# Down projections two rounds behind, and the first batch's opening rearranged, in a fused attention and mixture-of-experts layer

## The chip, the cores and the metric

The kernel runs on the 8 cores of one Trainium2 chip. Each core computes two of the 16 sequences ("batches" 0 and 1 below) with no exchange between cores. The metric is the device time of the slowest core in microseconds, median over runs. Engines: TensorE (PE), VectorE (DVE), ScalarE (ACT), GpSimd (POOL) and SyncE (SP, which only issues DMAs).

## The reference, cut to what matters

```python
x  = tokens                                   # (16, 512, 256)
xn = layernorm(x)
# attention: 16 heads, 16-wide queries and keys, 64-wide values
q, k, v = l2norm(queries), l2norm(keys), l2norm(values)
attn = square(relu(q @ k.T))                  # 512 x 512 per head
att  = tanh_norm(attn @ v) * tanh(silu(gates))
y1   = att_by_token @ Wout
# experts: 16 routed (top 4, inside the best 2 of 4 groups) and 2 shared, 128 wide
h  = silu(xn @ gate_w.T) * (xn @ up_w.T)      # per expert
y2 = sum over experts of combine[e] * (h @ down_w.T)
out = x + y1 + y2
```

Nothing in it depends on the order of a sequence's tokens, so they may be dealt over the partitions in any way that is also used for writing back.

## The kernel before, in words

All five engines run programs written out by hand; semaphores alone tie them together. Each float32 matrix is split into a high and a low float16 half (`x_h`, `x_l`), and a product is three float16 matmuls (`products`, L1518; `by_tokens`, L1646 to L1648).

**Opening (0 to about 44 us).** SP loads tokens, `raw_wa` (weights of queries and keys, then of values), the experts in six loads of three, later the gates' weights and the output weights. DVE does the layer norm, and finds a power of two for each group of weights (`scales`); with it ACT writes the high halves (`high_wa`, `high_chunk`) and DVE the low ones (`low_wa`, `low_chunk`). A chunk is one expert. PE projects queries and keys (`queries_keys`), then values (`project_values`). Queries and keys go through DRAM (`keep_qk`, `load_qk`) to come back as `qt` and `kt` with 64 rows per head of a pair: each half (high, low) stands there twice ("twins"). `value_sums` sums squares of values per head (a reduction on DVE), `value_scales` turns them into `vn_y`, and POOL multiplies the values by it (`unit_v`). `route` is a chain of 32 small DVE steps, each waiting for the one before, which ends in `mix`, the combine weights; PE turns them (`combine_rows`), ACT copies them to `rows_sb` (`combine_copy`), and SP spreads them over the partitions (`keep_combine`, `load_combine`). `braid` issues two chains' steps in turn; `some` takes a few steps of one.

**Rounds.** Then come, per batch, 16 rounds i = 0 to 15, with 18 experts (0 and 1 shared) and 32 score steps s (one step is a pair of heads by 128 keys). In a round PE does: `gate_up` "g" of expert i into the bank `wk`; `down` of expert i - 1; in some rounds a projection for the next batch (`queries_keys`, `project_values`) or turned tokens; `gate_up` "u" of expert i, again into `wk`; `values` of steps 2i - 2 and 2i - 1; `scores` of steps 2i and 2i + 1. ACT does `relu` 2i - 2, `silu` i, `relu` 2i - 1, other work (`square_late`, `high_chunk`, `square_heads`), and `hidden_hi` i. DVE squares the relu'd scores (`square`; in batch 0 ACT squares those of odd s, `square_scores`), weighs (`weigh`), and multiplies (`hidden`, which writes `hf`). POOL writes the low half `hl` from `hf` and `hh`. `down(n)` waits for `h_hi` and `h_lo`:

```python
                pe.wait_ge(h_hi, upto(b, EA, n + 1))
                pe.wait_ge(h_lo, upto(b, EA, n + 1))
```

`hf`, `hh` and `hl` have two buffers each. In batch 0 the low halves of the chunks and three reductions `largest_gate_up` (LATE_MAXIMA_AT) are done by DVE between rounds 0 and 15, and ACT squares late weights (`square_experts`, `square_gates`, `square_wo`) in rounds 1 to 3.

**Tail.** The gates of the heads, the last downs and the output projection (`output`); `finish` adds into `y_sb`, and SP stores it.

Of the kernel before, what the change touches and what calls it, by code (L numbers as in the profile page):

```python
# [84 lines left out]
LATE_MAXIMA_AT = {1: (3, 4), 2: (5,)}  # L85
# [4 lines left out]
EARLY_TOPS_AFTER = 3, 4  # L90
EXTRA_AT = (8, 10, 12, 14)
# [11 lines left out]
NC_ = 4  # L103
RSQRT_STEPS = 1 + 3 * len(RSQRT_ROUNDS)
# [34 lines left out]
def build_layer(nc, x, wa, w_exp, w_out, w_router, bias, ident, head_sel, row_table, tri, out):  # L139
    with ExitStack() as ctx:  # L140
# [58 lines left out]
        SPLIT_BEFORE = 2  # L199
# [17 lines left out]
        rows_sb, mix = sb("rows_sb", [P, P]), sb("mix", [P, NB, ROWS])  # L217
# [21 lines left out]
        hh, hl = sb("hh", [P, 2, T], F16), sb("hl", [P, 2, T], F16)  # L239
# [11 lines left out]
        an_a, an_y, an_t = sb("an_a", [P, 2, P]), sb("an_y", [P, P]), sb("an_t", [P, P])  # L251
# [71 lines left out]
        def squared_by_act(b, s):  # L323

            return b == 0 and s % 2 == 1

        def squares_by_dve(b, s):

            return 2 * sum(not squared_by_act(c, n) for c in range(b + 1) for n in range(s + 1 if c == b else STEPS))

# [71 lines left out]
        def _(sp):  # L402
            def load_x(b):
# [3 lines left out]
                sp.dma_start(x_sb[:, :, :], pick(x, b).rearrange("(k p) d -> p k d", p=P)).then_inc(x_loaded, 16)  # L407
# [1510 lines left out]
```

## Time and profile before

| | us |
|---|---|
| median of 3 runs | 370.84 (370.25 to 389.44) |
| profiled execution, its own time | 370.22 |
| its span, slowest core (core 3) | 368.4 |
| spans of all cores | 361.3 to 368.4 |
| PE busy | 331.4 (90%) |
| DVE busy | 268.7 (73%) |
| ACT busy | 242.4 (66%) |
| POOL busy | 69.0 (19%) |

The span is from the first to the last instruction; 1.8 us of the execution lie outside it. The two batches are not alike: PE is busy for all but a few us from 180 us on, and has its idle time and a lowered granted clock before 93 us, in the opening and in rounds 0 to 4 of batch 0.

### The profile page before, as it was taken

The page shows a single profiled execution, that of the slowest core. Times are in us where ns is not written, and L with a number is a line of the kernel's source. Part 1 is how long each engine was busy: PE and PEld are TensorE (multiplying, and loading weights), DVE is VectorE, ACT ScalarE, POOL GpSimd, SP SyncE. Part 2 cuts the span into 40 slices and gives each one's busy share as a digit, 9 for nine tenths or more (in the row PEclk, how much of TensorE's full clock was granted, in tenths as well). Part 3 has the DMA queues.
Part 4 walks back from the last instruction along what each step waited for, and adds up shares of the span by engine and source line. Part 5 has one row for each costly group of instructions (what it writes and reads, how often), then busy time and mean ns, then how long its engine had stood idle before and what let it go on. Part 6 is the DMA issues. An engine that isn't in the chain of part 4 may idle for free.

```text
span 368.4 us, 5855 instructions; the slowest of 8 cores (361.3 to 368.4 us)
## 1 busy us (share of the span) xinstructions
PE 331.4 (90%) x1956; PEld 163.2 (44%) x1956; DVE 268.7 (73%) x539; ACT 242.4 (66%) x365; POOL 69.0 (19%) x58
## 2 busy tenths in 40 slices
PE   0799857778999889897999999999999999999996
PEld 0645322234455335342444684444433443434485
DVE  1767899966687988797567994556665886665994
ACT  1778755696889796959876935565645545645781
POOL 0024033101213521111113001112116412113100
PEclk9999987896999999999999999999999999999999
DMA  6967894910002063100028341001104001103031
GB/s 173 288 224 181 277 318 132 306 34 28 30 29 87 0 202 100 42 30 29 6 73 274 81 150 57 3 34 53 30 28 115 29 30 57 31 3 116 2 116 57
DMA packets 18781, 35.52 MB, mean 96 GB/s; under 512 B 2880, under 2 KB 10432, under 8 KB 17344
## 3 DMA queue, kind: packets, MB, share of 16 engines
q1 hardware_dynamic: 18752, 35.15, 31.0%
q8 instruction: 16, 0.26, 0.3%
q14 instruction: 13, 0.11, 0.1%
HBM read 29.77 MB, written 5.37 MB: 95 GB/s over the span
## 4 chain that ended last, share of the span: by engine, by line
issue 48%; PE 31%; POOL 12%; DVE 4%; DMA 2%; ACT 2%; SPq 0%; POOLq 0%; DVEq 0%
PE sim_pair L1518 8%; POOL hl L1489 7%; PE wk L1518 7%; POOL v_sb L1482 5%; PE av L1622 4%; PE acc L1646 3%; PE acc L1648 2%; PE acc L1647 2%; DMA id<-ident 2%; PE sim_pair L1600 1%; ACT wa_h L1280 1%; PE acc L1518 1%; PE acc L1703 1%; PE sim_pair L1630 1%; DVE wa_l L899 1%
## 5 line engine op out<-in xcount | busy, mean ns | idle before, releaser
L750 DVE TENSOR_TENSOR ring<-ring 128x1024 f32<-128x1024 f32 x48 | 61.9, 1290 | 42.7 <-ACT ring L1311 42.6
L1489 POOL TENSOR_TENSOR hl<-hf,hh 128x512 f16<-128x512 f32 x36 | 44.9, 1247 | 248.4 <-ACT hh L1333 248.4
L1311 ACT ACTIVATE ring<-sim_pair 128x1024 f32<-128x1024 f32 x64 | 65.0, 1016 | 11.3 <-PE sim_pair L1600 5.9
L1518 PE MATMUL wk<-xh,slots 128*128 128x512 f16 x260 | 68.8, 388 | 0.9 <-DVE slots L890 0.6
L1622 PE MATMUL av<-ring,v_sb 128*64 128x512 f32 x256 | 64.9, 628 | 4.6 <-DVE ring L750 4.6
L1333 ACT ACTIVATE hh<-hf 128x512 f16<-128x512 f32 x36 | 22.6, 627 | 51.0 <-DVE hf L769 51.0
L1646 PE MATMUL acc<-slots,hh 128*128 128x256 f16 x144 | 40.0, 278 | 11.0 <-POOL hl L1489 6.9
L1648 PE MATMUL acc<-slots,hl 128*128 128x256 f16 x144 | 40.2, 279 | 0.0
L1647 PE MATMUL acc<-slots,hh 128*128 128x256 f16 x144 | 40.1, 278 | 0.0
L1518 PE MATMUL wk<-xl,slots 128*128 128x512 f16 x130 | 39.3, 384 | 0.0
L1518 PEld LDWEIGHTS wk<-xh,slots 128*128 128x128 f16 x260 | 23.2, 99 | 33.6 <-issue 12.6
L769 DVE SCALAR_TENSOR_TENSOR hf<-wk,up_scale,sg 128x512 f32<-128x512 f32 x31 | 23.2, 749 | 18.3 <-issue 8.5
L1622 PEld LDWEIGHTS av<-ring,v_sb 128*64 128x64 f32 x256 | 15.8, 138 | 33.0 <-issue 22.9
L1324 ACT ACTIVATE sg<-wk,inv_m 128x512 f32<-128x512 f32 x34 | 23.4, 688 | 10.4 <-PE wk L1518 9.9
L758 DVE TENSOR_TENSOR sg<-sg,comb 128x512 f32<-128x512 f32 x32 | 22.7, 711 | 3.3 <-ACT sg L1324 3.3
L1646 PEld LDWEIGHTS acc<-slots,hh 128*128 128x128 f16 x144 | 14.2, 99 | 21.8 <-issue 18.4
L1600 PE MATMUL sim_pair<-qt,kt 64*128 64x512 f16 x128 | 20.3, 391 | 2.4 <-DMA kt<-qk_rows 1.4
L1518 PEld LDWEIGHTS wk<-xl,slots 128*128 128x128 f16 x130 | 12.9, 99 | 16.0 <-issue 1.1
L887 DVE SCALAR_TENSOR_TENSOR slots<-slots,scale 128x512 f16<-128x512 f32 x18 | 14.8, 820 | 6.8 <-ACT slots L1298 6.7
L890 DVE SCALAR_TENSOR_TENSOR slots<-slots,scale 128x256 f16<-128x256 f32 (+2 forms) x21 | 18.4, 878 | 1.6 <-ACT slots L1298 1.6
L1482 POOL TENSOR_TENSOR v_sb<-v_sb,vn_y 128x512 f32<-128x512 f32 x12 | 18.1, 1532 | 1.4 <-DVE vn_y L672 1.4
L1296 ACT ACTIVATE slots<-slots,scale 128x512 f16<-128x512 f32 x18 | 12.9, 717 | 8.1 <-DVE slots L890 6.3
(282 smaller groups left out, 563.4 us busy)
## 6 DMA issues: line engine op xcount, KB each, us to landing
comb<-comb_rows SPq DMA_DIRECT2D x32, 256.0 KB, 3.3
slots<-w_exp SPq DMA_DIRECT2D x6, 1152.0 KB, 14.7
comb<-head_rows SPq DMA_DIRECT2D x28, 128.0 KB, 3.1
qk_rows<-qk_st SPq DMA_DIRECT2D x12, 256.0 KB, 2.9
raw_wa<-wa SPq DMA_DIRECT2D x2, 1024.0 KB, 10.8
qt<-qk_rows SPq DMA_DIRECT2D x2, 1024.0 KB, 7.6
kt<-qk_rows SPq DMA_DIRECT2D x2, 1024.0 KB, 8.7
x_sb<-x SPq DMA_DIRECT2D x2, 512.0 KB, 10.9
```

The source lines that it names most:

```text
L750: tt(tiles, tiles, tiles, ALU.mult).then_inc(square_done, 2)
L769: v.scalar_tensor_tensor(out=hf[:, e % 2, :], in0=up[:, :], scalar=up_scale[:, part_of(e):part_of(e) + 1], in1=sg[:, e % 2, :], op0=ALU.mu ...
L1311: a(ring[:, 2 * s % NR_:2 * s % NR_ + 2, :], sim_pair[s % 2][:, :, :], ACT.Relu).then_inc(relu_done, 2)
L1324: a(sg[:, e % 2, :], g[:, :], ACT.Silu, scale=inv_m[:, part_of(e):part_of(e) + 1]).then_inc(silu_done, 1)
L1482: tt(blk, blk, vn_y[:, k, half * 8:half * 8 + 8].unsqueeze(2).to_broadcast([P, 8, DV]), ALU.mult).then_inc(vn_done, 1)
L1489: tt(hl[:, n % 2, :], hf[:, n % 2, :], hh[:, n % 2, :], ALU.subtract).then_inc(h_lo, 1)
L1518: ins = mm(dst, w[k], xx[k], start=first and i == 0, stop=last and i == n - 1)
L1600: ins = mm(sim[(2 * s + half) % 4][:, :], kt[rows, pair, j * P:(j + 1) * P], qt[rows, pair, :], start=True, stop=True)
L1622: ins = mm(av[64 * half:64 * half + 64, :], v_sb[:, j, h * DV:(h + 1) * DV], ring[:, (2 * s + half) % NR_, :], start=(j == 0), stop=(j == ...
L1646: mm(bank, high[:, rows], w_high, start=begins, stop=False, skip_group_check=True)
L1647: mm(bank, high[:, rows], w_low, start=False, stop=False, skip_group_check=True)
L1648: return mm(bank, low[:, rows], w_high, start=False, stop=ends, skip_group_check=True)
```

## The change

1. **Down projections two rounds behind.** `DOWN_LAG = 2`: `down(i - 2)` follows the gate of round i, no down stands in round 1, and expert 15's goes into the tail between gate and up of expert 17. `hh` and `hl` get a third buffer; `hf` keeps two.
2. **VectorE's opening.** The values' low weights are made in two halves, and PE waits for the second half only before the value projections of the second half of the heads. `value_sums` 0 and 1 stand where the first 9 routing steps stood; the routing starts after `low_chunk(0)`; `value_scales(0, 0)` runs before `hidden(0)`, and the rest of the routing after it, alone. `query_scales(0)` moves to round 3, one `largest_gate_up` from round 1 to 2, one from 2 to 3. ACT also squares step 0.
3. **Queries and keys written once.** `keep_qk` writes 256 KB once instead of twice; `load_qk` reads it twice, with four DMAs for `qt` and six for `kt` instead of one each, half by half.
4. **4 KB packets.** Tokens are dealt as 4 consecutive tokens per partition, so a partition's tokens are one run of 4 KB in DRAM for `x_sb`, `y_sb` and the output (before: four runs of 1 KB).
5. `rows_sb`, `an_y` and `an_t` are put into `xf`, with one more wait (`combine_kept`, in `turned`).

```diff
-LATE_MAXIMA_AT = {1: (3, 4), 2: (5,)}
+LATE_MAXIMA_AT = {1: (3,), 2: (4,), 3: (5,)}
+QUERY_SCALES_AT = 3
+NH_ = 3
+QK_LOADS = 16 * 2 * (2 + 3)
+DOWN_LAG = 2
-        SPLIT_BEFORE = 2
+        SPLIT_BEFORE = 3
...
         def squared_by_act(b, s):
-            return b == 0 and s % 2 == 1
+            return b == 0 and (s == 0 or s % 2 == 1)
...
-                sp.dma_start(x_sb[:, :, :], pick(x, b).rearrange("(k p) d -> p k d", p=P)).then_inc(x_loaded, 16)
+                sp.dma_start(x_sb[:, :, :], pick(x, b).rearrange("(p k) d -> p k d", k=NB)).then_inc(x_loaded, 16)
...
             def keep_qk(b, n):
                 sp.wait_ge(qk_lo, upto(b, NQ, n + 1))
-                kind, half = n // 2, n % 2
-                for twin in range(2):
-                    parts = (slice(2 * twin, 2 * twin + 2), slice(twin, 4, 2))[kind]
-                    sp.dma_start(qk_rows[kind][half, parts, :, :].rearrange("c p t -> p c t"),
-                                 stage(b, n)).then_inc(qk_kept[n], 16)
+                sp.dma_start(qk_rows[n // 2][n % 2].rearrange("c p t -> p c t"), stage(b, n)).then_inc(qk_kept[n], 16)
             def load_qk(b, kind):
-                for n in range(2 * kind, 2 * kind + 2):
-                    sp.wait_ge(qk_kept[n], upto(b, 32, 32))
-                sp.dma_start((qt, kt)[kind][:, :, :],
-                             qk_rows[kind].rearrange("a j (d m) t -> (a j d) m t", m=NP_)).then_inc(qk_loaded, 16)
+                for half in range(2):
+                    sp.wait_ge(qk_kept[2 * kind + half], upto(b, 16, 16))
+                    rows = [qk_rows[kind][half, c].rearrange("(d m) t -> d m t", m=NP_) for c in range(2)]
+                    both = qk_rows[kind][half].rearrange("c (d m) t -> (c d) m t", m=NP_)
+                    at = 64 * half
+                    sp.dma_start((qt, kt)[kind][at:at + 32, :, :], both).then_inc(qk_loaded, 16)
+                    if kind:
+                        sp.dma_start(kt[at + 32:at + 48, :, :], rows[1]).then_inc(qk_loaded, 16)
+                        sp.dma_start(kt[at + 48:at + 64, :, :], rows[0]).then_inc(qk_loaded, 16)
+                    else:
+                        sp.dma_start(qt[at + 32:at + 64, :, :], both).then_inc(qk_loaded, 16)
...
-            for n in range(NQ):
-                keep_qk(0, n)
             for kind in range(2):
+                for half in range(2):
+                    keep_qk(0, 2 * kind + half)
                 load_qk(0, kind)
...
             some(maxima, 2)
             rest(maxima)
-            dve.wait_ge(small_loaded, SMALL)
-            some(routing, 2)
+            value_sums(0, 0)
             row_maxima(2, 3, side)
-            some(routing, 3)
-            braid(scales(GU[0], 2, 3, side), some_of(routing, 4))
+            value_sums(0, 1)
+            rest(scales(GU[0], 2, 3, side))
             for n in range(NQ):
                 qk_lengths(0, n)
+            key_scales(0)
+            value_sums(0, 2)
             low_chunk(0)
-            key_scales(0)
-            value_sums(0, 0)
+            dve.wait_ge(small_loaded, SMALL)
             braid(constants(0), some_of(routing, 6))
-            query_scales(0)
-            value_sums(0, 1)
-            value_sums(0, 2)
+            value_sums(0, 3)
+            braid(value_scales(0, 0), some_of(routing, VN_STEPS))
             low_chunk(1)
-            value_sums(0, 3)
-            some(routing, 6)
...
                     if b == 0 and i == 0:
-                        braid(value_scales(0, 0), routing)
+                        rest(routing)
+                    if b == 0 and i == QUERY_SCALES_AT:
+                        and_light(query_scales(0))
...
-            high_wa(VAL)
+            for half in range(2):
+                high_wa(VAL, value_cols(half))
...
                         relu(b, 2 * i - 2)
+                        if squared_by_act(b, 2 * i - 2):
+                            square_scores(b, 2 * i - 2)
...
                     gate_up(b, "g", i, wk)
-                    if i:
-                        down(b, i - 1)
+                    if i >= DOWN_LAG:
+                        down(b, i - DOWN_LAG)
...
                 gate_up(b, "g", E, turns[0])
-                down(b, E - 1)
+                down(b, E - 2)
...
                 gate_up(b, "g", E + 1, turns[2])
+                down(b, E - 1)
                 gate_up(b, "u", E + 1, turns[3])
```

What moves on the engines, by their programs. PE, batch 0, rounds 0 to 2, before: after the scores of round 0, gate of expert 1 (`wk`), and at once the down of expert 0 (`acc`), whose three rows come four times.

```order
L1600 MATMUL sim_pair<-qt,kt 128x512 x4
L1518 MATMUL wk<-xh,slots 128x512 x4
L1518 MATMUL wk<-xl,slots 128x512 x2
L1646 MATMUL acc<-slots,hh 128x256
L1647 MATMUL acc<-slots,hh 128x256
L1648 MATMUL acc<-slots,hl 128x256
```

The same place now: gate and up of expert 1, the turned combine weights, and the first `values`.

```order
L1618 MATMUL sim_pair<-qt,kt 128x512 x4
L1536 MATMUL wk<-xh,slots 128x512 x4
L1536 MATMUL wk<-xl,slots 128x512 x2
L1536 MATMUL wk<-xh,slots 128x512 x4
L1536 MATMUL wk<-xl,slots 128x512 x2
L1577 MATMUL av<-id,mix 128x128
L1640 MATMUL av<-ring,v_sb 64x512 x4
```

The down of expert 0 now comes behind the gate of expert 2.

DVE, around the first `hidden` (`hf`), before: routing steps up to the first running sum `pre` ahead of it, and the values' scales (`vn_`) braided with the routing behind it.

```order
L724 COPY sc_b<-pre 128x64
L725 TENSOR_REDUCE cnt<-more 128x4
L728 TENSOR_TENSOR pre<-pre 128x4x16
L769 SCALAR_TENSOR_TENSOR hf<-av,up_scale,sg 128x512
L670 TENSOR_SCALAR vn_a<-vn_a,eps_v 128x4x8
L728 TENSOR_TENSOR pre<-pre 128x4x16
L571 TENSOR_SCALAR vn_y<-vn_a 128x4x8
```

Now: the values' scales end and the second chunk's low half (`slots`) stands ahead of `hf`, and 17 of the 32 routing steps stand behind it.

```order
L688 TENSOR_TENSOR vn_y<-vn_y,kn_a 128x4x8
L730 TENSOR_SCALAR sc_m<-sc_m 128x64
L903 SCALAR_TENSOR_TENSOR slots<-slots,scale 128x512
L906 SCALAR_TENSOR_TENSOR slots<-slots,scale 128x256
L785 SCALAR_TENSOR_TENSOR hf<-av,up_scale,sg 128x512
L733 MEMSET pre 128x4x8 x2
L735 MAX top<-sc_m 128x8 x4
L738 TENSOR_TENSOR more<-sc_m,top 128x64
```

So the scales moved ahead of `hf`, and the memsets, the maxima and the seven steps after them moved behind it.

SP, opening, before: eight writes, then one load each for `qt` and `kt`.

```order
L457 DMA qk_rows<-qk_st 128x2x512 x4
L457 DMA qk_rows<-hh 128x2x512 x2
L457 DMA qk_rows<-hl 128x2x512 x2
L464 DMA qt<-qk_rows 128x4096
L464 DMA kt<-qk_rows 128x4096
```

Now: four writes, and ten loads of 16 or 32 partitions; those of `qt` stand ahead of the writes of the keys.

```order
L467 DMA qk_rows<-qk_st 128x2x512 x2
L476 DMA qt<-qk_rows 32x4096
L481 DMA qt<-qk_rows 32x4096
L476 DMA qt<-qk_rows 32x4096
L481 DMA qt<-qk_rows 32x4096
L467 DMA qk_rows<-hh 128x2x512
L467 DMA qk_rows<-hl 128x2x512
L476 DMA kt<-qk_rows 32x4096
L478 DMA kt<-qk_rows 16x4096
L479 DMA kt<-qk_rows 16x4096
```

Each write and load of the keys now has four DMAs of `qt` ahead of it in SP's queue.

## Rows read from the trace of the kernel before

**Rows 1.** Stretches: busy PE, PEld, DVE, ACT, POOL; PE clock; DMA share; GB/s.
```profile
4.00:6.00 2.00, 0.00 (x0) 0.00 (x0) 0.00 (x0) 0.00 (x0) 0.00 (x0) 1.00 0.80 160
12.00:14.00 2.00, 2.00 (x10) 1.66 (x10) 1.36 (x7) 0.20 (x1) 0.00 (x0) 1.00 1.06 311
46.00:58.00 12.00, 6.42 (x30) 3.19 (x26) 11.66 (x38) 6.76 (x11) 5.84 (x5) 0.86 0.87 296
```
**Rows 2.** Waits of PE, 40 to 93 us: who, for whom, total, times, longest.
```profile
PE av L1622 <- DVE ring L750: 4.4, 2, 2.4
...
PE sim_pair L1600 <- DMA kt<-qk_rows: 1.4, 1, 1.4
```
**Rows 3.** Timeline of PE, rounds 1 to 3 of batch 0: start, duration, instruction.
```profile
51.66 0.27 PE L1646 MATMUL acc<-slots,hh 128*128 128x256 f16 x1 [3.34 <-issue]
...
58.72 3.38 PE L1622 MATMUL av<-ring,v_sb 128*64 128x512 f32 x8 [2.39 <-DVE ring L750]
76.87 1.94 PE L1622 MATMUL av<-ring,v_sb 128*64 128x512 f32 x8
```
**Rows 4.** Timeline of DVE, 48 to 76 us.
```profile
48.90 0.75 DVE L769 SCALAR_TENSOR_TENSOR hf<-av,up_scale,sg 128x512 f32<-128x512 f32 x1
50.22 0.23 DVE L728 TENSOR_TENSOR pre<-pre 128x64 f32<-128x64 f32 x1
50.48 1.16 DVE L729 TENSOR_TENSOR pre<-pre,cnt 128x64 f32<-128x64 f32 x1
53.19 0.85 DVE L741 SCALAR_TENSOR_TENSOR mix<-sc_s,cnt 128x64 f32<-128x64 f32 x1
56.61 2.06 DVE L750 TENSOR_TENSOR ring<-ring 128x1024 f32<-128x1024 f32 x1
64.23 3.40 DVE L962 TENSOR_REDUCE big_gu<-slots 128x3 f32<-128x1536 f32 x2
75.56 1.21 DVE L750 TENSOR_TENSOR ring<-ring 128x1024 f32<-128x1024 f32 x1
```
**Rows 5.** Timeline of POOL, 50 to 60 us.
```profile
50.39 1.17 POOL L1489 TENSOR_TENSOR hl<-hf,hh 128x512 f16<-128x512 f32 x1 [18.93 <-ACT hh L1333]
52.91 4.67 POOL L1482 TENSOR_TENSOR v_sb<-v_sb,vn_y 128x512 f32<-128x512 f32 x4 [1.35 <-DVE vn_y L672]
```
**Rows 6.** Timeline of ACT, POOL and PE around round 4 of batch 0.
```profile
77.03 1.90 ACT L1259 ACTIVATE agg<-raw_wa 128x2048 f16<-128x2048 f32 x1
83.97 0.67 ACT L1324 ACTIVATE sg<-wk,inv_m 128x512 f32<-128x512 f32 x1
83.23 1.20 POOL L1489 TENSOR_TENSOR hl<-hf,hh 128x512 f16<-128x512 f32 x1 [10.61 <-ACT hh L1333]
84.58 0.37 PE L1646 MATMUL acc<-slots,hh 128*128 128x256 f16 x1 [3.84 <-POOL hl L1489]
87.10 1.91 PE L1518 MATMUL wk<-xh,slots 128*128 128x512 f16 x4
93.02 1.04 PE L1518 MATMUL wk<-xh,slots 128*128 128x512 f16 x4
```
**Rows 7.** Timeline of PE: gate's end, down's start, in later rounds of both batches.
```profile
175.30 0.27 PE L1646 MATMUL acc<-slots,hh 128*128 128x256 f16 x1 [1.30 <-POOL hl L1489]
292.06 0.59 PE L1518 MATMUL wk<-xl,slots 128*128 128x512 f16 x2
293.02 0.27 PE L1646 MATMUL acc<-slots,hh 128*128 128x256 f16 x1 [0.37 <-POOL hl L1489]
```
**Rows 8.** DMA issues (KB each, median us to landing), and ACT's first wait.
```profile
comb<-head_rows SPq DMA_DIRECT2D x28, 128.0 KB, 3.1
kt<-qk_rows SPq DMA_DIRECT2D x2, 1024.0 KB, 8.7
9.53 1.06 ACT L1247 ACTIVATE comb<-raw_wa 128x1024 f32<-128x1024 f32 x1 [7.51 <-DMA raw_wa<-wa]
```
**Rows 9.** Timeline of SP's queue, 207 us on.
```profile
206.73 1.70 SPq L449 DMA_DIRECT2D comb<-head_rows  x3
```

More of the change, by code:

```diff
@@ L216, in build_layer @@
         v_sb = sb("v_sb", [P, NB, H * DV])
-        rows_sb, mix = sb("rows_sb", [P, P]), sb("mix", [P, NB, ROWS])
+        mix = sb("mix", [P, NB, ROWS])
         stats = sb("stats", [P, NB, 6])
@@ L313, in build_layer, with value_cols @@
         a_done, a_hi, a_lo, y_done = sem("a_done"), sem("a_hi"), sem("a_lo"), sem("y_done")
+        def value_cols(half):
+            return slice(V_AT + half * T, V_AT + half * T + T)
         def later(b, d=1):
@@ L323, in squared_by_act, with squares_by_act @@
         def squared_by_act(b, s):
-            return b == 0 and s % 2 == 1
+            return b == 0 and (s == 0 or s % 2 == 1)
         def squares_by_dve(b, s):
             return 2 * sum(not squared_by_act(c, n) for c in range(b + 1) for n in range(s + 1 if c == b else STEPS))
+        def squares_by_act(s):
+            return sum(squared_by_act(0, n) for n in range(s + 1))
         def parity(b):
@@ L343, in stage @@
         def stage(b, n):
-            return (hh, hl)[n - 2][:, :, :] if b == 0 and n >= 2 else qk_st[:, n % 2, :, :]
+            return (hh, hl)[n - 2][:, 0:2, :] if b == 0 and n >= 2 else qk_st[:, n % 2, :, :]
         def squares(b, s):
@@ L508, in body @@
                     sp.wait_ge(y_done, upto(b, KD, 0))
-                    sp.dma_start(pick(out, later(b, -1)).rearrange("(k p) d -> p k d", p=P),
+                    sp.dma_start(pick(out, later(b, -1)).rearrange("(p k) d -> p k d", k=NB),
                                  y_sb[:, :, :]).then_inc(stored, 16)
@@ L1021, in _ @@
             some(maxima, 1)
-            low_wa(VAL)
+            for half in range(2):
+                low_wa(VAL, value_cols(half), half + 2)
             rest(eps_of(QK, eps_qk, 0))
@@ L1057, in body @@
                     light = chain(*light_work(b, i, last, next_norm, next_route, values_1, values_0, heads_0))
-                    if i:
+                    if i and not squared_by_act(b, 2 * i - 2):
                         square(b, 2 * i - 2)
@@ L1275, in square_wo, with high_wa @@
                 square_late(raw_wo.rearrange("p (m n) -> p m n", m=2), 1, 3, LATE_SQUARES - 1)
-            def high_wa(g):
+            def high_wa(g, cols):
                 act.wait_ge(scale_step[g], SCALE_STEPS)
-                a(wa_h[:, :, sections[g]], raw_wa[:, :, sections[g]], ACT.Copy,
-                  scale=scale[:, g:g + 1]).then_inc(wa_hi, 1)
+                a(wa_h[:, :, cols], raw_wa[:, :, cols], ACT.Copy, scale=scale[:, g:g + 1]).then_inc(wa_hi, 1)
             def high_gates(m):
@@ L1384, in _ @@
             upper_qk(0, 0, first_banks[0])
-            high_wa(VAL)
+            for half in range(2):
+                high_wa(VAL, value_cols(half))
             for n in range(1, NQ):
@@ L1658, in down @@
                 for k in range(NB):
-                    ins = by_tokens(k, hh[:, n % 2, :], hl[:, n % 2, :], down_part(n, 0), down_part(n, 1),
+                    ins = by_tokens(k, hh[:, n % NH_, :], hl[:, n % NH_, :], down_part(n, 0), down_part(n, 1),
                                     first=(n in (0, EARLY)), last=(n == EARLY - 1))
-                    if n == E - 1 and k == 0:
+                    if n == E - DOWN_LAG and k == 0:
                         ins.then_inc(qk_free, 32)
```

50 lines of the change are left out of this document (26 added, 24 removed).

## The prediction

> **What bounds the kernel now.** First the busy times by stretch. PE has 331.4 of 368.4 us, so time can be won only where it idles or where its granted clock falls; DVE is nearly full in one place, 11.66 of 12 us from 46 to 58 [rows 1], and there PE has 6.42 of 12 us and a mean clock of 0.86. Then PE's waits: from 40 to 93 us there are 13 us of them: 4.4 for squares of scores and 1.4 for keys [rows 2], 3.3 in round 1 [rows 3] and 3.8 in round 4 [rows 6] ahead of a down. Behind 93 us they are short. So the opening and rounds 0 to 4 of batch 0 decide, and there the reader should ask of each wait what else was late. From the timeline I took the chain of rounds 1 to 4. In round 1 PE stands from the end of the gate of expert 1, 3.34 us, until 51.66 for a down whose low half POOL made at 50.39 to 51.56 [rows 3, 5]; the silu that `up` needs ended at 51.7 too, so this wait alone cost little. Then PE stands from about 56.2 to 58.72 for the square of step 0, which DVE did at 56.61, in 2.06 us [rows 3, 4].
>
> **Terms of the sum, made against the profiled execution's own 370.22 us**, which lies 0.6 us below the median of the runs. Minus is gained.
>
> (1) *4 KB packets.* Weights of queries and keys start the scale chain at 9.53, when their load lands [rows 8]; the token load lies ahead of it in the queue. From 4 to 6 us the DMAs moved 160 GB/s at share 0.80, later 311 [rows 1]. The 0.32 MB of those 2 us would take 1.1 us at the later rate: -0.9. Bounds 0 (the two cores of a pair may share the limit) and -1.3 (the stretch from 3 us on counted likewise).
>
> (2) *Values' weights in halves, routing and scales turned round, up to the first `values`.* PE wins 0.6 us once in front of the value projections, but DVE sets the pace here. I walked DVE's program with the trace's durations. Its two idle waits at 34.4 and 36.9 us (2.6 us together) now hold two value sums of 0.63 us; ahead of `hf` it has some 12 small steps less, so `hf` starts near 46.3, not 48.90 [rows 4]. ACT makes `hh`, POOL makes `hl` from 48.15 and then, as `vn_y` is ready, the four products with the values in a row: 1.17 + 4.67 = 5.84 us [rows 5], until 54.0. Behind `hf` stand 17 routing steps. Alone they take 0.25 us each (`pre` at 50.22 took 0.23); this would end near 51.5. But a step of two inputs that meets a POOL instruction ends only with it: 1.16 us for `pre` at 50.48 against 0.23, 0.85 for `mix` at 53.19 [rows 4], POOL's running from 50.39 and 52.91 [rows 5]. I count one such step for each of the 5 POOL instructions, so 5 steps by 54.0, and 9 more at 0.2 each: `mix` is ready at 55.7, against 54.04 before. The Trainium skill has this as a rule (SBUF — State Buffer, "SBUF: two separate sides": the shared port pair of VectorE and GpSimd is locked for a whole instruction and the other "fully blocks"); by it too the end is 55.7 and not 51.5, and the 1.16 us row agrees. Turning and copying take `values` to 56.45; squares 0 and 1 are then long done by ACT. Before: 58.72. So -2.3. Bounds: -5.1 if the steps slip between POOL's instructions (`values` at 53.6, then the ACT queue of relu, square, silu, relu, square is what comes last), 0 if routing ends 2.3 us later still.
>
> (3) *Rounds 2 and 3.* The second of the two waits for a square [rows 2], 2.0 us in round 2, had a double reduction in front of it, 3.40 us [rows 4]; one of the two moves back a round (1.7), and square 0 (1.2 us plus the 0.85 that POOL cost it) is gone from DVE. DVE works from `mix` to the end of square 4 without a pause, 54.04 to 76.7, 22.7 us. Less 2.05 (square 0), 1.7 (reduction) and 1.5 (the low chunk that met POOL, 2.7 instead of 1.2) gives 17.4, so square 4 ends at 55.7 + 17.4 = 73.1, and `values` of round 3 start there instead of 76.87 [rows 3]: 3.8 in all, -1.5 more. Bounds -1.2 and -2.0 (PE could be there at 70.8).
>
> (4) *Round 4.* Before, gate 4 ended at 80.6 and PE stood until 84.58 for the low half of expert 3, which waited in ACT's queue behind two squares of late weights from 77.03 on [rows 6]. The clock fell to half, so down and `up` together took from 84.58 to 89.7. Now down 2 is ready at once, and `up` waits for silu 4 alone. ACT's queue to it is as long as before but begins earlier; the gates' weights land near 71.5 and those of the output near 73.6 (issued after the combine weights, which leave at about the same time as before), so silu 4 ends near 79.4 and `up` near 80.7. DVE then comes last: with the reduction put into round 3 and the chunk's low half, square 6 ends near 82.2, `hf` 4 at 83.5, and gate 5 starts at 84.6 against 93.02 [rows 6]: 8.4 in all, -4.6 more. That holds if the clock stays at 2.4 GHz, as it did before over a wait of 1.5 us. Bounds: -2.5 (only the end of the wait moves, from 87.10 to the silu's end at 84.65) and -6.0. `query_scales` (1.2 us) lies in the 3.4 us that DVE then waited for ACT.
>
> (5) *Later downs of batch 0.* In the timeline, downs of rounds 10, 12, 13 and 14 came 0.4, 1.0, 0.2 and 1.5 us late; the last is 175.30, with 1.30 idle by the row [rows 7] and 0.16 more, by which the modelled end of a matmul reaches past its place in the pipeline. In round 12 the square of step 22 ended at 160.7 and is late next, which leaves 0.2 of the 1.0; in round 13 ACT's relu is. The others have nothing behind them: -2.0. Bounds -1.3 and -3.0. The three waits for a relu in this stretch (3.0 us) stay.
>
> (6) *Batch 1.* Eight of its downs start late, 2.7 us together; two matmuls of 0.22 us from 292.06 on would let the down start at 292.50, and it started at 293.02 [rows 7]. Next late is `hf` for the following gate, at least 0.35 us early in each round, and DVE's and ACT's path through a round is 5.9 us against PE's 6.4. I take -2.5; bounds -1.4 and -2.7. In the tail a down changes places and nothing is added.
>
> (7) *The end.* The last stores have runs of 2 KB instead of 1 KB: -0.2, bounds 0 and -0.5. *Free:* the wait in `turned` (the combine weights are in DRAM tens of us before), the three buffers, the DMAs of batch 1 (20 us ahead of their use). *Queries and keys:* 1 MB less is written; SP issues ten loads, and I have the last keys issued by 39 and landed near 42 to 43, where PE needs them at 43.4 (before: 45.69, 1.4 us late [rows 2]). ACT does not turn to relu 0 before 48.3, so 5 us of slack cover it.
>
> Sum: -0.9 - 2.3 - 1.5 - 4.6 - 2.0 - 2.5 - 0.2 = -14.0, so 356.2 by the profiled execution, 356.5 with part of the 0.6 to the median. All small ends: 6.4 less, 363.8; all large ones: 20.6 less, 349.6.
>
> **Rivals.** (A) *The routing is not held up.* Then (2) is -5.1 and what follows keeps most of it, some 1.5 us more: 352. For it: between POOL's instructions some steps ran in 0.2 us. Against: the 1.16 and 0.85 us rows. (B) *The waits change their names.* DVE is full from 46 to 76 us, so only the square taken from it (1.2) and round 4's wait (2.5) count, later downs give way to squares and relus (0.7 left of 2.0), batch 1 gives 0.8: 5.2 less, 365. For it: 11.66 of 12 us [rows 1], and the three relu waits show ACT close behind. Against: DVE's own contention shrinks too, and batch 1 has room. (C) *The row loads are served one after another.* Ten loads follow each other from 29.8 us; at t us each the keys land at 29.8 + 10t, and `values` come 5.6 us later instead of at 56.45; in batch 1 they are issued at 193.1 and needed at 225.4, a loss of 10t - 32.3. Against 13.9 us of gains the kernel is slower than before once 20t exceeds 67.3, from t = 3.4 us; at 4 us it ends at 383. For it: 128 KB took 3.1 us to land [rows 8], close to 3.4. Against: three of these were issued within 1.70 us [rows 9], so they overlap, and 1 MB landed in 8.7. The Trainium skill's rule speaks for this one (DMA: Bandwidth & Descriptors, "Measured (HBM→SBUF, 128 partitions, SWDGE, issued from GpSimd)": batch DMAs to 1 MiB or more); taken as about 2 us of fixed cost for each, from the same page, its estimate is 20 us for ten if nothing overlapped, which no run here shows.
>
> **How the numbers follow.** Forecast 0.64; (A) 0.12; (B) 0.19; (C) 0.03; 0.02 for something unseen on the slow side. The range 350 to 364 holds the forecast with its bounds, (A), and the near part of (B). About 2% is what a measurement of this kernel tells from no change: 363.4 and 378.3 are the marks. Faster by over 2%: forecast, (A) and a fifth of (B), 0.80; same 0.16; slower 0.04.
>
> **What the changed kernel's profile would show.** (1) ACT's first square starts near 8.6. (2) `mix` ends near 55 with one slow step per POOL instruction; the first `values` start near 55.5 and wait for the copied combine weights, not for DVE's square. (3) and (4): gate 5 starts near 84, and no down waits for POOL anywhere. (6) Batch 1's rounds without head sums take 6.4 us. (7) `kt` lands before 45. I am wrong if the keys land after 48, if routing ends past 58, if the clock still falls in round 4, or if squares or relus wait where the downs did.

## The result and the profile after

| | before | changed |
|---|---|---|
| median, same chip | 370.54 us | 360.92 us |
| range of the runs compared | 369.81 to 370.84 | 360.27 to 361.33 |
| ratio | | 0.9745, interval 0.9719 to 0.9771 |
| profiled execution, own time | 370.22 | 361.19 |
| span, slowest core | 368.4 (core 3) | 359.4 (core 1) |

The change is 2.5% faster, 9.5 us by the ratio. The forecast was 356.5, in a range of 350 to 364: inside the range, and 4.4 us too fast. Runs in which one die ran at a lower clock are left out of every comparison; where a profiled run was such a run, only its undisturbed cores are read.

Stretches of the changed kernel (busy PE, PEld, DVE, ACT, POOL; PE clock; DMA share; GB/s), to stand beside [rows 1].

```profile
4.00:6.00 2.00, 0.00 (x0) 0.00 (x0) 0.00 (x0) 0.00 (x0) 0.00 (x0) 1.00 1.33 167
46.00:58.00 12.00, 8.43 (x24) 3.08 (x26) 11.42 (x29) 7.47 (x13) 5.15 (x5) 0.57 0.97 327
```

From 46 to 58 us VectorE is as full as before, and PE's mean clock on the slowest core fell from 0.86 to 0.57, so part of its 8.43 busy us is slowness (over the eight cores it was 0.68 to 0.86 and is 0.50 to 0.87). PE's waits from 40 to 93 us, against [rows 2]:

```profile
PE sim_pair L1618 <- DMA kt<-qk_rows: 5.8, 1, 5.8
PE av L1640 <- DVE ring L766: 3.4, 3, 2.2
PE wk L1536 <- DVE hf L785: 0.9, 1, 0.9
PE wk L1536 <- ACT sg L1339: 0.8, 1, 0.8
```

No down waits for POOL any more. The keys, 1.4 us late before, are 5.8 us late. PE's timeline, against [rows 3, 6]:

```profile
56.44 2.47 PE L1640 MATMUL av<-ring,v_sb 128*64 128x512 f32 x8 [0.57 <-ACT xf L1249]
64.05 1.94 PE L1640 MATMUL av<-ring,v_sb 128*64 128x512 f32 x8 [0.60 <-DVE ring L766]
73.69 2.81 PE L1640 MATMUL av<-ring,v_sb 128*64 128x512 f32 x8 [2.18 <-DVE ring L766]
79.00 0.27 PE L1664 MATMUL acc<-slots,hh 128*128 128x256 f16 x1
83.27 1.94 PE L1640 MATMUL av<-ring,v_sb 128*64 128x512 f32 x8 [0.61 <-DVE ring L766]
85.79 1.04 PE L1536 MATMUL wk<-xh,slots 128*128 128x512 f16 x4
```

The first `values` start at 56.44 (58.72 before), those of round 3 at 73.69 (76.87), gate 5 at 85.79 (93.02). ACT's silu 4, for which `up` waits, against [rows 6]:

```profile
79.67 0.67 ACT L1339 ACTIVATE sg<-wk,inv_m 128x512 f32<-128x512 f32 x1
```

DVE and POOL around the routing, against [rows 4, 5]:

```profile
44.92 0.74 DVE L785 SCALAR_TENSOR_TENSOR hf<-av,up_scale,sg 128x512 f32<-128x512 f32 x1
47.06 3.98 DVE L744 TENSOR_TENSOR pre<-pre 128x64 f32<-128x64 f32 x4
51.08 0.97 DVE L745 TENSOR_TENSOR pre<-pre,cnt 128x64 f32<-128x64 f32 x1
53.52 0.23 DVE L757 SCALAR_TENSOR_TENSOR mix<-sc_s,cnt 128x64 f32<-128x64 f32 x1
46.81 1.15 POOL L1507 TENSOR_TENSOR hl<-hf,hh 128x512 f16<-128x512 f32 x1 [17.17 <-ACT hh L1348]
47.92 4.04 POOL L1500 TENSOR_TENSOR v_sb<-v_sb,vn_y 128x512 f32<-128x512 f32 x4
```

Five routing steps of 0.2 us took 4.95 us together, one for each POOL instruction that ran. Behind 93 us the waits of PE until 222 us are, before and then changed:

```profile
PE sim_pair L1518 <- ACT ring L1311: 3.0, 3, 1.7
PE acc L1646 <- POOL hl L1489: 2.1, 2, 1.3
```
```profile
PE sim_pair L1536 <- ACT ring L1326: 3.8, 3, 1.7
PE av L1640 <- DVE ring L766: 1.1, 1, 1.1
```

The waits for POOL, 2.1 us, went; 0.8 us more for relus and 1.1 for a square came.

Ahead of that, in round 4, lies a difference that the slowest core alone does not show. In the kernel before, six of the eight cores (2 to 7) waited 3.84 us for the low half (3.83 on core 2), and had a mean clock of 0.66 to 0.83 from 82 to 92 us; cores 0 and 1 waited 2.24 us and stayed at 1.00. In the changed kernel all eight stand at 1.00 there. Core 5, before and changed:

```profile
82.00:92.00 10.00, 9.27 (x45) 4.43 (x46) 6.69 (x17) 5.54 (x9) 1.85 (x2) 0.68 0.12 26
```
```profile
82.00:92.00 10.00, 10.00 (x63) 4.11 (x62) 8.52 (x23) 7.93 (x13) 1.72 (x2) 1.00 0.24 54
```

**All eight cores.** One core against another misleads here, since cores differ by 3 us in the opening alone. So I read four marks from each core's timeline: the start of `hidden` 0 on DVE (h0), of gate 5 on PE (g5), of batch 1's first scores (b1), and the end of the span. From g5 to b1 every kernel below takes 132.4 to 132.8 us in the median, before and after alike. The rest, as medians over the eight cores of the profiled run (or as many as are named), with the mean over runs of the mean core span, and the ratio of the slowest core's time to that of before:

| kernel | h0 | h0 to g5 | b1 to end | mean span (before on its chip) | ratio, interval |
|---|---|---|---|---|---|
| before | 47.25 | 44.16 | 143.05 | 365.0 to 365.7 | 1 |
| changed | 44.98 | 39.06 | 141.14 | 357.6 | 0.9745, 0.9719 to 0.9771 |
| changed_again | 43.99 | 38.97 | 141.08 | 357.4 (365.3) | 0.9746, 0.9693 to 0.9799 |
| lag1 (4 cores) | 44.40 | 40.20 | 142.90 | 360.2 (365.3) | 0.9877, 0.9849 to 0.9905 |
| lag_alone (6 cores) | 47.45 | 38.77 | 141.22 | 360.5 (365.3) | 0.9856, 0.9816 to 0.9896 |
| order_before | 45.23 | 38.76 | 140.96 | 359.3 (365.3) | 0.9835, 0.9804 to 0.9867 |
| packets_1kb | 45.25 | 39.10 | 141.22 | 358.2 (365.3) | 0.9769, 0.9735 to 0.9803 |
| rows_twice | 43.88 | 38.77 | 141.06 | 356.9 (365.3) | 0.9778, 0.9743 to 0.9813 |
| sp_order (4 cores) | 44.27 | 38.74 | 141.28 | 356.5 (365.3) | 0.9753, 0.9720 to 0.9786 |
| products_after_mix | 44.04 | 39.12 | 141.09 | 356.8 (365.3) | 0.9743, 0.9714 to 0.9773 |
| sp_order_products | 44.30 | 38.90 | 141.06 | 355.4 (365.0) | 0.9718, 0.9697 to 0.9740 |
| last_experts_late | 44.43 | 36.32 | 141.12 | 355.1 (365.0) | 0.9721, 0.9682 to 0.9760 |
| late_load_alone | 44.00 | 39.58 | 141.07 | 357.2 (365.0) | 0.9809, 0.9783 to 0.9834 |
| all_together | 44.41 | 37.69 | 141.11 | 355.5 (365.7) | 0.9712, 0.9685 to 0.9739 |

The medians fall by 2.3, 5.1 and 1.9 us, which is more than the 8.0 of the median span, since each is taken by itself. Means over the eight cores add up: of 7.8 us (365.8 to 358.0) 2.6 come ahead of h0, 3.4 from there to gate 5 (43.05 to 39.62), 1.9 in batch 1, and the rounds between cost 0.1. In the stretch to gate 5, cores 0 and 1 before took 39.95 us and the other six 43.3 to 44.3: 4.3 us apart in the median, of which 1.6 is the longer wait and the rest goes with the lower clock behind it.

### The profile page after: what moved, and what is told of

It reads as the page before. It is cut to its first block and busy times, and to the rows that moved or that the text cites. A ratio compares the mean times of both kernels' runs of the same rounds, so it can differ in the third digit from the quotient of the medians.

```text
span 359.4 us, 5864 instructions; the slowest of 8 cores (356.3 to 359.4 us)
## 1 busy us (share of the span) xinstructions
PE 326.6 (91%) x1956; PEld 163.1 (45%) x1956; DVE 267.3 (74%) x539; ACT 242.7 (68%) x367; POOL 67.9 (19%) x58
## 5 line engine op out<-in xcount | busy, mean ns | idle before, releaser
L766 DVE TENSOR_TENSOR ring<-ring 128x1024 f32<-128x1024 f32 x47 | 59.9, 1274 | 42.4 <-ACT ring L1326 42.3
L1640 PE MATMUL av<-ring,v_sb 128*64 128x512 f32 x256 | 63.6, 617 | 5.3 <-DVE ring L766 4.7
L1665 PE MATMUL acc<-slots,hh 128*128 128x256 f16 x144 | 39.3, 273 | 0.0
L1664 PE MATMUL acc<-slots,hh 128*128 128x256 f16 x144 | 39.3, 273 | 0.0
L1666 PE MATMUL acc<-slots,hl 128*128 128x256 f16 x144 | 39.3, 273 | 0.0
L1536 PEld LDWEIGHTS wk<-xh,slots 128*128 128x128 f16 x260 | 22.8, 99 | 36.2 <-issue 13.0
L1618 PE MATMUL sim_pair<-qt,kt 64*128 64x512 f16 x128 | 21.1, 396 | 7.0 <-DMA kt<-qk_rows 5.8
L1618 PEld LDWEIGHTS sim_pair<-qt,kt 64*128 64x128 f16 x128 | 4.8, 94 | 34.7 <-issue 28.1
L1332 ACT ACTIVATE ring<-ring 128x1024 f32<-128x1024 f32 x17 | 18.0, 1057 | 1.6
```

Of the source, the lines that this page charges most:

```text
L766: tt(tiles, tiles, tiles, ALU.mult).then_inc(square_done, 2)
L1536: ins = mm(dst, w[k], xx[k], start=first and i == 0, stop=last and i == n - 1)
L1618: ins = mm(sim[(2 * s + half) % 4][:, :], kt[rows, pair, j * P:(j + 1) * P], qt[rows, pair, :], start=True, stop=True)
L1640: ins = mm(av[64 * half:64 * half + 64, :], v_sb[:, j, h * DV:(h + 1) * DV], ring[:, (2 * s + half) % NR_, :], start=(j == 0), stop=(j == ...
L1664: mm(bank, high[:, rows], w_high, start=begins, stop=False, skip_group_check=True)
L1665: mm(bank, high[:, rows], w_low, start=False, stop=False, skip_group_check=True)
```

## The experiments

**1. The lag, taken away and alone.** In the changed kernel:

```diff
-DOWN_LAG = 2
+DOWN_LAG = 1
-                down(b, E - 2)
+                down(b, E - 1)
...
-                down(b, E - 1)
```

> The changed kernel with the downs one round behind again (the third buffer stays). In the changed kernel the low half of expert 3 is made at 78.94 to 80.14 us and that gate's matmuls end at 79.0, so a down of expert 3 in round 4 would wait 1.1 us, not 3.8 as before; in rounds 1 to 3 a later wait for a square covers it. Theory (the lag is worth what its waits are worth now): +1.0 in round 4, 0 in the rest of batch 0, +1.9 in batch 1, so 363.8 us, 2.9 slower than the changed kernel, and gate 5 near 86.8. Rival (the lag alone carries the terms of the prediction, round 4 at least 2.5, later downs 2.0, batch 1 2.5): 368, gate 5 near 88.5 or later. Second rival (PE's waits only change names): 361, same as the changed kernel.

Measured: 0.9877, 4.8 us more than the changed kernel (0.0131 of 369.3), between the theory's 2.9 and the rival's 7. Batch 1 gives back 1.8 us, as expected, and the rounds from g5 to b1 nothing in the median. From h0 to gate 5 the median is 1.1 us longer, also as the theory had it, and the cores' mean span 2.8 us (360.2 against 357.4). But the theory's wait of 1.1 us was 2.2 to 3.8 us long on these four cores, and the longest is that of before:

```profile
81.69 0.27 PE L1664 MATMUL acc<-slots,hh 128*128 128x256 f16 x1 [3.80 <-POOL hl L1507]
```

That is round 4 on core 3, which took 42.9 us from h0 to gate 5; core 7 waited 2.20 and took 38.5, as little as the quickest cores of the changed kernel. So the mean core bears out the theory's sum though not its wait, and the 2 us more in the device time, which is the slowest core's, are in no profile.

The kernel before with `down(b, i - 2)`, the tail and `finish_early` moved alike, and two buffers kept:

> The kernel before with the down projections two rounds behind and nothing else (hh and hl keep two buffers). Taking the lag back from the changed kernel cost 4.8 us. Theory (the lag is worth what PE waited for low halves: 3.8 us in round 4 on cores whose silu came late, next late is silu 4, 1.4 to 2.4 us gained; batch 1 1.9 us; the rest of batch 0 up to 1): 4.5 us faster than before, ratio 0.988. Rival 1 (VectorE, full from 46 to 76 us, keeps the pace of before without the new order, so only batch 1 counts): 2 us faster, 0.995. Rival 2 (the lag does it all and the order nothing): 8 us faster, 0.978.

Measured: 0.9856, 5.3 us faster than before (two runs); the theory said 4.5. h0 to gate 5 is 38.77 in the median, all that the whole change reaches there, without any new order on VectorE; on cores 5 and 7, which wait 2.6 us for silu 4 and then run at a mean clock of 0.83 from 82 to 92 us, it is 42.0. On the other four, `up` is late for silu 4 by 1.0 us; core 0:

```profile
80.22 1.04 PE L1518 MATMUL wk<-xh,slots 128*128 128x512 f16 x4 [1.00 <-ACT sg L1324]
```

So the two parts overlap in rounds 1 to 4: 44.16 falls to 40.20 by the rest without the lag, to 38.77 by the lag without the rest, to 39.06 by both. By means over cores, in which the two quick cores of before count too, it is 43.05 to 40.45, 39.84 and 39.62, an overlap of 2.4 us. In the device time no overlap is resolved: 4.5 us by the rest, 5.3 by the lag, 9.4 by both.

**2. VectorE's order put back** (the block of the opening as before, `query_scales(0)` early, late maxima in rounds 1, 1 and 2, step 0 squared by VectorE; the halves stay):

```diff
-            value_sums(0, 0)
+            dve.wait_ge(small_loaded, SMALL)
+            some(routing, 2)
...
-                        rest(routing)
+                        braid(value_scales(0, 0), routing)
```

> The changed kernel with VectorE's old opening order (routing steps ahead of the value sums, values' scales braided with the routing behind the first hidden, query scales early, step 0 squared by VectorE, the late maxima in rounds 1, 1, 2); the values' low weights stay in halves. Theory (the order gave terms 2 and 3): the first values start near 58.5 and those of round 3 near 76.5, +3.8, so 364.7 us. Rival (the keys, which land at 48.2 in the changed kernel, set the pace of rounds 0 and 1 whatever the order): the first values near 57.5, +1.0, 361.9. Second rival (the order is worth all of it, round 4 too): +7, 368.

Measured: 0.9835, 3.3 us more than the changed kernel; the theory said 3.8. But not where it said. Two executions of the changed kernel had h0 at 44.98 and 43.99, so one against one tells little; but the ten runs of the table that have both the new order and 4 KB packets lie at 43.9 to 45.0 (median 44.3), and this one at 45.23, 0.9 us later. From g5 to b1 it loses 0.2 us. Nothing is lost from h0 to gate 5 (38.76), and the first `values` follow h0 by 9.82 us on every core, where the changed kernel needs 10.0 to 11.5: there the new order buys nothing. That run was the fastest of five, with a mean span of 358.0 where the other four had 359.4 to 359.9; where these 1.4 to 1.9 us lie was in no profile and stays open.

**3. Packets of 1 KB again** (`"(p k) d -> p k d"` back to `"(k p) d -> p k d"` at four places):

> The changed kernel with the tokens dealt in runs of 1 KB as before (input, residual and output). In the changed kernel the tokens landed at 6.3 us instead of 7.9 and ACT's first square began at 8.86 instead of 9.53, but the first projection began at 17.71 against 17.86. Theory (something else came last behind the squares, so the packets gave 0.15 us at the front and at most 0.5 at the end): at most 0.5 us slower than the changed kernel, ratio 0.9745 to 0.976. Rival (the prediction's size, 0.9 at the front and 0.2 at the end): 1.1 slower, 0.9775.

Measured: 0.9769, 0.9 us more, but the intervals overlap. The cores' mean span points the same way (358.2 against 357.4), and so does h0, 45.25, 0.9 us behind the median of the ten runs named above. ACT's first square starts at 8.32 in the median of eight cores against 7.74 in changed_again, but single cores spread from 6.9 to 9.8. So the prediction's size (1.1) is nearer than the 0.15 that I had read from core 1 against core 3, and is not resolved from nothing.

**4. The keys.** Queries and keys written twice and loaded whole, as before:

```diff
-                    sp.dma_start((qt, kt)[kind][at:at + 32, :, :], both).then_inc(qk_loaded, 16)
+                sp.dma_start((qt, kt)[kind][:, :, :],
+                             qk_rows[kind].rearrange("a j (d m) t -> (a j d) m t", m=NP_)).then_inc(qk_loaded, 16)
```

> The changed kernel with queries and keys written twice and loaded by one 128-partition DMA each, in the queue order of before. Keys landed at 48.2 us in the changed kernel and PE stood 5.8 us for them. Theory: with one wide load they land near 45.7 as before, round 0's scores move up by 2.5 us, and the first values start near 55.3 instead of 56.4, when the combine weights are copied; PE also keeps its 2.4 GHz in round 1. 359.9 us, 1.0 faster than the changed kernel. Rival (VectorE and the routing set rounds 0 to 4 anyway): keys at 45.7, but 360.9, the same.

and only the order in SP's queue, writes ahead of loads:

```diff
-                for half in range(2):
-                    keep_qk(0, 2 * kind + half)
-                load_qk(0, kind)
+            for n in range(NQ):
+                keep_qk(0, n)
+            for kind in range(2):
+                load_qk(0, kind)
```

> The changed kernel with the four writes of queries and keys issued first and the ten loads behind them; loads and sizes as in the changed kernel. Theory 1 (narrow loads are slow: from 40 to 46 us the DMAs were busy at a share of 1.0 to 1.1 and moved 117 to 172 GB/s, against 294 to 357 for the wide loads before): keys still land near 48, and the time stays 360.9. Theory 2 (the keys' writes stood behind the queries' loads in the queue): keys land near 45.5 and the time is 359.9.

The first scores start at 46.6 in the changed kernel (median; 45.0 in changed_again), at 42.4 with whole loads, at 44.7 with the queue's order alone. DMA from 40 to 46 us, in the kernel before, the changed one and rows_twice:

```profile
40.00:46.00 6.00, 4.62 (x24) 1.96 (x22) 5.97 (x21) 5.21 (x11) 0.00 (x0) 1.00 0.98 318
```
```profile
40.00:46.00 6.00, 2.43 (x12) 0.88 (x9) 5.96 (x37) 3.86 (x8) 0.00 (x0) 1.00 1.04 140
```
```profile
40.00:46.00 6.00, 3.95 (x19) 1.40 (x17) 5.96 (x36) 4.10 (x9) 0.00 (x0) 1.00 0.99 286
```

And the loads of keys, changed and rows_twice (KB each, median us to landing), against [rows 8]:

```profile
kt<-qk_rows SPq DMA_DIRECT2D x4, 256.0 KB, 7.4
kt<-qk_rows SPq DMA_DIRECT2D x8, 128.0 KB, 8.2
```
```profile
kt<-qk_rows SPq DMA_DIRECT2D x2, 1024.0 KB, 9.0
```

With six of them in flight, a load of an eighth of the size takes as long as the whole: at about the same share of busy time the DMAs move half as much, all traffic of the stretch counted. The Trainium skill has a rule for this (SBUF — State Buffer, "Door 1: The DMA port swizzle"): a transfer to 32 or fewer partitions reaches at most half of the ports that one to 128 reaches, and moves little more than half as much. The trace agrees in kind, 140 against 318 and 286. Still neither kernel is faster than the changed one: with whole loads 0.9778, with the other order 0.9753 (two runs). The keys came earlier in both, but the 1 us that the theories promised for it did not come. The first `values` follow h0 by 10.0 to 10.5 us on all but one core in all three kernels, since the combine weights come 8.84 us after it; with whole loads PE still waits 1.7 to 3.0 us for `mix` on every core. Late keys add to this only where they come last, as on the changed kernel's core 1 (11.5 us).

**5. POOL's products behind the routing.**

```diff
                     if b == 0 and n == 0:
+                        pool.wait_ge(route_step, ROUTE_STEPS)
                         for m in range(NB):
                             unit_v(0, m)
```

> The changed kernel, where POOL's four products with the values wait until the last routing step is done. In the changed kernel the combine weights are ready 8.84 us after the start of hidden 0 on every core, and four steps from 47.06 us took 3.98 us instead of 0.9 while POOL ran its products. Theory (a step of two inputs that meets a POOL instruction ends only with it): without them the weights are ready 5.5 to 6.2 us after hidden 0 starts, the first values start 7.5 to 8.5 us after it instead of 10.0, and VectorE comes 2.5 us earlier to its later work; 1.5 to 2 us faster than the changed kernel, ratio 0.970. Rival (the steps wait for something else, their own chain or PE): weights at 8.84 as before, the values later by POOL's 4.0 us, 1 to 3 us slower than the changed kernel, 0.98. Third way: weights early, but round 1's silu, relus and the late keys set the first values, and the time is the same.

DVE and POOL, core 2:

```profile
44.00 0.75 DVE L785 SCALAR_TENSOR_TENSOR hf<-av,up_scale,sg 128x512 f32<-128x512 f32 x1
46.15 1.77 DVE L744 TENSOR_TENSOR pre<-pre 128x64 f32<-128x64 f32 x4
47.95 0.23 DVE L745 TENSOR_TENSOR pre<-pre,cnt 128x64 f32<-128x64 f32 x1
49.66 0.22 DVE L757 SCALAR_TENSOR_TENSOR mix<-sc_s,cnt 128x64 f32<-128x64 f32 x1
49.92 1.63 DVE L903 SCALAR_TENSOR_TENSOR slots<-slots,scale 128x512 f16<-128x512 f32 x1
49.97 4.67 POOL L1500 TENSOR_TENSOR v_sb<-v_sb,vn_y 128x512 f32<-128x512 f32 x4 [2.91 <-DVE mix L757]
```

The mechanism holds to the tenth: the four steps fall from 3.98 to 1.77 us (one still meets `hl`), the next from 0.97 to 0.23, and `mix` ends 5.9 us after h0 on all eight cores instead of 8.84. Now the low chunk meets the products, 1.63 instead of 0.74. The first `values` come 7.4 to 9.3 us after h0, no longer 10.0. Yet the time is the same, 0.9743. The mean span is 0.6 us lower; the rest was lost in round 2, where six of the eight cores wait 1.4 to 4.5 us for the combine weights and need 38.7 to 42.0 us from h0 to gate 5; the two that don't wait need 37.2 and 36.4. Core 5, DVE's waits from 50 to 90 us and SP's queue:

```profile
DVE sg L774 <- DMA comb<-comb_rows: 4.5, 1, 4.5
DVE slots L903 <- ACT slots L1313: 1.1, 1, 1.1
```
```profile
52.74 1.91 SPq L426 DMA_DIRECT2D comb_rows<-xf  x4
58.57 1.75 SPq L438 DMA_DIRECT2D comb<-comb_rows  x4
```

The four writes of 8 KB took until 58.57 to be counted as landed, with three expert loads of 1.15 MB ahead of them in the queue, and the first of the loads behind them landed at 66.1. The changed kernel has the same wait, 1.5 us on core 1 and 0.3 to 0.6 on two others. It became the last one once the routing was fast: the third way of the expectation in kind, by another wait than it named.

**6. Towards a faster version.** The writes of experiment 4 ahead of the loads and the products behind the routing:

> The changed kernel with the four writes of queries and keys ahead of the ten loads and POOL's products behind the routing. With the products moved alone, gate 5 came 36.4 to 42.0 us after hidden 0, against 39.0 in the changed kernel, and on the late cores VectorE waited 2.5 to 4.5 us for the combine weights in round 2. Theory (the combine weights' small writes stand behind 2.3 MB of expert weights; earlier keys also bring those loads forward by 2 us): the waits shrink, gate 5 at 38 us after hidden 0, 0.5 to 1 us faster than the changed kernel, ratio 0.972. Rival (the keys matter nowhere and the waits stay): 0.9745.

Then also the last experts' load behind the combine weights:

```diff
-            for n in range(FIRST_LOADS + 1, EA // LOAD):
-                load_experts(n)
+            load_experts(FIRST_LOADS + 1)
             keep_combine(0)
             for e in range(NC_):
                 load_combine(0, e)
+            load_experts(FIRST_LOADS + 2)
```

> As the run before, and the last load of three experts (1.15 MB) goes behind the combine weights; its square moves from round 2 to 3 and the square of the output weights from 3 to 4. Theory: the writes of the combine weights land within 3 us, VectorE does not wait in round 2, and gate 5 comes 36.4 us after hidden 0 on every core, as on the best core with the products moved alone: 2.4 us faster than the changed kernel, ratio 0.968. Rival (the late weights, which now land last, hold ACT or VectorE in rounds 3 and 4 instead): 0.9745 or slower.

and this without the products' move:

> The writes ahead of the loads and the last three experts' load behind the combine weights, squares moved as in the run before, but POOL's products where the changed kernel has them. Theory (routing held up by POOL sets the first values, 10.0 us after hidden 0, and the load only shortens waits behind it): 0 to 0.7 us faster than the changed kernel, ratio 0.9735; the difference to the run before, some 2 us, is the price of POOL's products meeting the routing. Rival (the load is all of it): 0.968 like the run before.

Measured 0.9718, 0.9721 and 0.9809. The first is where its theory put it (0.972), but its interval nearly reaches the changed kernel's 0.9745, and gate 5 comes 38.9 us after h0, not 38. In the second the writes are landed 2.8 us after the first issue on every core, and gate 5 comes 36.2 to 36.4 us after h0 on five cores of eight, as the theory said. SP and PE, core 3:

```profile
51.37 1.71 SPq L426 DMA_DIRECT2D comb_rows<-xf  x4
54.14 1.76 SPq L438 DMA_DIRECT2D comb<-comb_rows  x4
```
```profile
80.44 1.04 PE L1537 MATMUL wk<-xh,slots 128*128 128x512 f16 x4
```

On the other three ACT waits 1.7 to 2.6 us for the gates' weights and they need 39.1 to 40.4: the rival's wait on some cores, and the slowest core sets the time, so 0.9721 and not 0.968. The third kernel is 3.2 us slower than the second (0.0088), with a mean span of 357.2 against 355.1: 2.1 to 3.2 us is the price of POOL's products meeting the routing in this order of loads. But its theory missed: it was to be no slower than the changed kernel (0.9735) and is 2.4 us slower. In it ACT waits 1.0 to 4.4 us for the gates' weights on seven of eight cores, so moving the last load back has a price of its own there. At last everything together:

```diff
             load_experts(FIRST_LOADS + 1)
+            load_wa(GATE)
             keep_combine(0)
```

> The changed kernel with POOL's products behind the routing, queries and keys written twice and loaded by one wide DMA each in the old queue order, the gates' weights loaded ahead of the combine weights (square in round 2), the last three experts behind them (square in round 3), the square of the output weights in round 4. With the last experts late alone, five of eight cores reached gate 5 at 36.2 to 36.4 us after hidden 0; the other three waited 1.7 to 2.6 us for the gates' weights, and one of them 4.6 us for keys. Theory (both waits are gone, since wide loads landed keys at 40.4 to 45.0 and the gates' weights come 1 MB earlier): all cores at 36.3 us, mean span 354.5, and 357.5 for the slowest, ratio 0.968. Rival (0.5 MB more stands ahead of the combine weights, and 1 MB more is written: VectorE waits for them again): 0.972 or slower, gate 5 at 38 to 40 us after hidden 0.

Measured 0.9712, 0.9685 to 0.9739: 0.3% below the changed kernel, with overlapping intervals; the rival's 0.972 is as near as the theory. What is shown is the mean core: 355.0 to 355.8 us in its four runs against 356.6 to 357.9 in three of the changed kernel, and device times of 359.0 to 359.6, on different chips. On core 7 VectorE waits 1.9 us for the combine weights and ACT for the last experts:

```profile
DVE sg L771 <- DMA comb<-comb_rows: 1.9, 1, 1.9
ACT agg L1272 <- DMA slots<-w_exp: 4.8, 2, 2.8
```

Whatever is loaded last is now waited for. The changed kernel on the same chip as experiments 1 (second kernel), 3 and 5 gave 0.9746:

> The changed kernel once more, to stand beside the other runs on their own chip. Ratio to before 0.9745 as measured, 359.9 if before takes 369.3 here. Every theory expects the same.

## Why the prediction was right, and where not

The direction and the range held; the forecast of -14.0 us met -9.5. Two of its signs of being wrong came in part: the keys landed after 48 on one core (48.2; before 45, as forecast, on only one of eight), and squares and relus waited where the later downs did. By its steps:

(1) *Packets, -0.9 and -0.2 at the end.* About right: -0.9 by time, not resolved from nothing, and -0.9 at h0.

(2) *To the first values, -2.3.* 58.72 to 56.44 on the slowest core looks like the 56.45 of the working, but that is luck: the working leaves out the 0.9 us of (1), with which it is 55.5, as the prediction's last paragraph says. `hidden` 0 came at 44.92, where 46.3 less 0.9 was forecast, and the keys landed at 48.2, not 42 to 43, which cost this core 1.5 us. All of the gain is ahead of h0: from h0 to the first `values` it was 9.82 us before on every core and is 10.0 to 11.5 now. The step on the routing held: `mix` 8.84 us after h0 (9.4 forecast), one slow step for each of POOL's five instructions, and experiment 5 shows the cause; the rule of the Trainium skill that stood beside it (SBUF — State Buffer, "SBUF: two separate sides") agrees with the 3.98 and 1.77 us. Of the 3 us at h0 (47.25 to 44.3 in the median of the ten runs), the order has 0.9 and the packets 0.9; the halves and the rest are not separated. "5 us of slack" for the keys failed: I had priced the ten loads by their issue and by wide loads' landing.

(3) *Rounds 2 and 3, -1.5, by the order.* Did not hold as its own term: with the old order h0 to gate 5 is no longer. The moved reduction and square bought nothing on PE's path there.

(4) *Round 4, -4.6, by the lag.* Held for the median core, where the lag alone gives 5.4 us; the mean core gains 3.2. (3) and (4) together were to bring gate 5 to 38.3 us after h0; it is 39.06, and 38.77 with the lag alone, from 44.16. Silu 4 was forecast to end near 79.4 and started at 79.67. The condition that the clock stays held too: 1.00 from 82 to 92 us on all eight cores, in both profiled executions, and without it the gain would be far smaller, as cores 5 and 7 of lag_alone show (42.0, where the six slower cores had 44.2). But I took the slowest core's stall for everyone's. On cores 0 and 1 before, where the clock had stayed, h0 to gate 5 was 39.95, so two of eight had 1 us to gain.

(5) *Later downs, -2.0.* Failed: 132.4 us before, 132.5 after. The wait went from POOL to relus (+0.8) and a square (+1.1), which is rival (B) in this stage. I had named a square and a relu as next late in two of the four rounds and nothing in the others. With the lag taken away (lag1) the stretch takes 132.5 us as well.

(6) *Batch 1, -2.5.* -1.9: right in kind, too large by a quarter.

So the missing 4.5 us are 2.0 of (5), 0.6 of (6), and some 2 ahead of gate 5, where 9.3 was forecast and the eight cores' median moved by 6.3 (90.7 to 84.4; 7.8 in the second profile, 82.9). Of the rivals, (C) did not come: the six loads of the keys overlapped and landed within 10.3 us of the first issue (37.95 to 48.2), though together at half the rate. (A) described what experiment 5 made, and "what follows keeps most of it" was wrong: the combine weights' DMA took it.

## What to carry to other kernels

Ask of every stall what is late next on each of the engines and queues, and ask it on all cores: a change that removes the slowest core's stall gains only down to the next core or the next wait. Ask of a stall also whether the clock falls behind it: here the lower clock went with some 2.7 us on six cores, more than the 1.6 by which they had waited longer than the other two. When two edits both aim at one stall, run each alone; in the stretch with the stall their gains overlapped by 2.4 us of the mean core. Small DMAs on which a chain hangs (8 KB of weights) belong ahead of megabytes that are needed later, if those can bear it, and a load of many bytes goes faster to all 128 partitions, though here no device time hung on it.

## What the hardware showed that I had not expected

A wait's length does not alone decide PE's clock. Before, the two cores that waited 2.24 us for a low half in round 4 kept it, and the six that waited 3.84 us lost it. Stretches from 82 us on of core 0 and then of core 3:

```profile
82.00:86.00 4.00, 4.00 (x29) 1.51 (x28) 3.38 (x9) 2.42 (x6) 1.34 (x1) 1.00 0.30 66
86.00:93.00 7.00, 7.00 (x42) 3.26 (x40) 5.05 (x16) 6.53 (x10) 0.25 (x1) 1.00 0.14 40
```
```profile
82.00:86.00 4.00, 1.42 (x7) 1.02 (x8) 3.33 (x4) 3.91 (x7) 1.20 (x1) 0.62 0.00 0
86.00:93.00 7.00, 7.00 (x37) 2.88 (x34) 3.83 (x10) 2.86 (x6) 1.32 (x1) 0.73 0.10 37
```

By these alone a longer wait would be the reason. But core 3 of lag1, after its wait of 3.80, ran at 1.00 from 82 to 86 us, and core 5 of lag_alone, after one of 2.63 for silu 4, at 0.66 from 86 to 91. What decides is open. In the opening the first projection ran at either level behind the same 1.31 us of idling:

```profile
17.86 1.01 PE L1518 MATMUL wk<-xh,wa_h 128*128 128x512 f16 x2 [1.31 <-ACT xh L1175]
```
```profile
17.71 0.59 PE L1536 MATMUL wk<-xh,wa_h 128*128 128x512 f16 x2 [1.31 <-ACT xh L1191]
```

(before, core 3, and changed, core 1). So the clock of one core is no effect of a change; how many of eight lose it in a stage can be one, and the eight cores together show it.
